# A gather network's dense units: the count ring reloaded in four transfers instead of eight

## The chip, the cores and the metric

One core of one Trainium2 chip runs the kernel. The metric is device time in microseconds of one execution. Three runs of the kernel before took 13,880.21, 13,829.57 and 13,881.59 us; their median is 13,880.21 us.

## The reference, cut to what matters

Four graph layers follow one another on 12,500 nodes of 64 features with 200,000 edges: a graph attention layer, a standard deviation over the neighbours, a GINE layer and a chain of four SAGE layers. Each ends in a residual and a layer norm. All but the attention layer need one thing most of all, a sum over the edges:

```python
messages = jnp.take(x, src, axis=0)
sum_msgs = jax.ops.segment_sum(messages, tgt, num_segments=num_nodes)   # deviation layer; GINE and SAGE alike
x = _layernorm(x + layer(x, edge_index), axis=-1)
```

The destination of an edge is drawn as `12500 * u ** 2`, so low-numbered nodes receive far more edges than high-numbered ones.

## The kernel before

The nodes lie in 98 tiles of 128. After the attention pass ("gat") the kernel counts, for each of the first 49 destination tiles, how many edges lead from every source node to every destination node, and stores this as bf16 tables `counts[t]` in DRAM: 98 blocks of 128 x 128 for each destination tile t, 32 KB a block. Six passes then use the same counts: dev (the deviation), gine, sage1, sage2, sage3 and sage4.

In such a pass the sum over the edges to one dense destination tile is a matrix product, 98 matmuls of one count block by that block's rows of a node table `XP` (three bf16 parts side by side, so 192 columns in gine, sage1 and sage4, 96 in sage2 and sage3, 384 in dev). This is one **dense unit**. The matmuls of line 970 add into PSUM in two halves of 49 blocks. dev's rows are too wide for the table of all 98 source tiles, so dev goes over the 49 destination tiles twice, with 49 source blocks each time: its unit has 49 blocks, in halves of 28 and 21.

The count blocks come through a **ring** of 98 block places in SBUF, the size of one unit of the five later passes; dev uses the first 49 places. The ring is cut into pieces (`PIECES`, line 54). SP reloads a piece for the next unit as soon as TensorE has used it for this one: `load_piece` (line 559 on) waits for `piece_used[j]`, then issues one DMA (line 563) of 128 rows, which counts up `piece_loaded[j]`. TensorE (`dense_unit`) waits for `piece_loaded[j]` ahead of each piece, runs its blocks and counts up `piece_used[j]` with the last one. All reloads go through SP's one queue, in the order of the pieces. VectorE (`take_dense`, lines 1820 to 1831) waits for the last piece of a half, folds its three parts (line 1826) and adds the sum to the accumulator (line 1830); TensorE starts the same half of the next unit after that.

The edges to the other tiles are done in **cold rounds**: GpSimd gathers rows by index (line 657), VectorE builds one-hot matrices (line 1780), TensorE multiplies (line 998), VectorE adds (line 1787). The program spreads the cold rounds over the units: on TensorE the round stands behind the unit it belongs to, and most units have none, so that several units follow each other directly (a burst). dev has its cold rounds in its first half alone. After every seven units VectorE runs a node step (division, norm and the next pass's rows), which lies between that unit's sums and the next ones.

Of the kernel before, what the change touches and what calls it, by code (L numbers as in the profile page):

```python
# [50 lines left out]
ROUND_COLS = SLOTS * C  # L51
TURN_SHARE = (1 << 16) // TB + 1
AHEAD = 5
PIECES = [14, 14, 14, 7] * 2
PIECE_AT = [sum(PIECES[:j]) for j in range(len(PIECES))]
SRC_HALF = TILES // 2
UNIT = (TILES + 1) * LAT
assert STEPS * TB == KT and 2 * STEPS == BLOCKS and sum(PIECES) == TILES and WIDE_ROW % 2 == 0
assert PAIRS * 2 * TB == TILES and SLOTS % 4 == 0 and SLOTS & (SLOTS - 1) == 0 and (N_EDGES - FULL_GROUPS * GE) % C == 0
# [28 lines left out]
def build(nc, x, edge_attr, src_r, dst_r, dst_b, src_c, dst_c, w, out):  # L88
    ctx = ExitStack()
    with ctx:  # L90
# [3 lines left out]
        def sem(name):  # L94
            return ctx.enter_context(nc.semaphore(name))
# [47 lines left out]
        pair_hot, pair_agg, pair_acc = sem("pair_hot"), sem("pair_agg"), sem("pair_acc")  # L143
        piece_loaded = [sem(f"piece_loaded_{j}") for j in range(len(PIECES))]
        piece_used = [sem(f"piece_used_{j}") for j in range(len(PIECES))]
        xp_loaded, dense_read, dense_added = sem("xp_loaded"), sem("dense_read"), sem("dense_added")
# [286 lines left out]
        def pieces_before(k, j):  # L433

            halves = len(PIECES) // 2
            return sum({"dev": 2 * KT if j < halves else 0}.get(p["name"], KT) for p in passes[1:k] if p["parts"] == 3)
# [5 lines left out]
        def pieces_of(k, half):  # L442

            both = range(len(PIECES))
            if passes[k]["name"] == "dev":
                return both[2 * half:2 * half + 2]
            return both[half * len(PIECES) // 2:(half + 1) * len(PIECES) // 2]

        def load_four(eng, spans, s, g):
# [299 lines left out]
        def _(pe):  # L749
# [207 lines left out]
            def dense_unit(k, t, u, srcs):  # L957

                ps = passes[k]
                n = 3 * ps["n"]  # L960
                XP = XP_flat[:, 0:srcs * n].rearrange("p (b w) -> p b w", b=srcs)
                for half in range(2):
                    pe.wait_ge(dense_read, u * 2 + (units_before(k) + half + 1))
                    settle(pe)
                    pieces = pieces_of(k, half)
                    for j in pieces:
                        pe.wait_ge(piece_loaded[j], u * 16 + (16 * pieces_before(k, j) + 16))
                        settle(pe)
                        for b in range(PIECE_AT[j], PIECE_AT[j] + PIECES[j]):
                            last = pe.matmul(ps_dense[half][:, 0:n], RING[:, b, :], XP[:, b, :],  # L970
                                             start=(b == PIECE_AT[pieces[0]]), stop=(j == pieces[-1] and b == PIECE_AT[j] + PIECES[j] - 1))
                        last.then_inc(piece_used[j], 1)
# [343 lines left out]
        def _(ve):  # L1316
# [444 lines left out]
            def pass_dense(k):  # L1761
# [58 lines left out]
                def take_dense(t, u, half):  # L1820

                    done = u * 2 + (units_before(k) + half + 1)
                    j = pieces_of(k, half)[-1]
                    ve.wait_ge(piece_used[j], u + (pieces_before(k, j) + 2))
                    settle(ve)
                    ve.tensor_reduce(DSUM[:, half, 0:n], ps_dense[half][:, 0:3 * n].rearrange("p (q v) -> p v q", q=3), X_AXIS, ALU.add).then_inc(dense_read, 1)  # L1826
                    ve.wait_ge(dense_read, done + 2)
                    settle(ve)
                    a = acc[:, bass.ds(t, 1), :]
                    ve.scalar_tensor_tensor(a, DSUM[:, half, 0:n].unsqueeze(1), FLAG[:, 0:1], a, ALU.mult, ALU.add).then_inc(dense_added, 1)  # L1830
                    ve.wait_ge(dense_added, done)
                    settle(ve)
# [82 lines left out]
```

## Time and profile before

| | |
|---|---|
| median of three runs | 13,880.21 us (13,829.57 to 13,881.59) |
| the profiled execution | 13,861.31 us, span 13,859.5 us |
| TensorE, weight loads | busy 56%, 40% of the span |
| VectorE, ScalarE, GpSimd | busy 36%, 13%, 33% |
| TensorE's granted clock | 0.73 of full speed on average |
| the six passes with dense units | 5,678 to 13,820 us of the span |
| reloads of the ring | 1,764 of 448 KB and 588 of 224 KB |

The attention pass and the building of the counts fill the first 5,660 us or so; the change does not touch them. Busy shares are means over stages with different limits. What a change to the ring is worth is read in the stages that use it: how fast TensorE goes through the blocks there, how fast the DMA engines bring them, and which of the two the other waits for. A timeline row gives start, length, engine, line, operation, how many instructions were merged, and in brackets the engine's idle time before them with what ended it. "issue" means that the profile shows nothing that the engine waited for.

### The profile page before, as it was taken

What the parts mean: (1) busy time and instruction counts of PE and PEld (TensorE: products, weight loads), DVE (VectorE), ACT (ScalarE), POOL (GpSimd) and SP (SyncE); (2) the same over time, 40 slices, a digit from 0 to 9 for tenths busy, and PEclk for the clock granted to TensorE, in tenths of its full rate; (3) what the DMA queues carried; (4) which work ended last, traced back from release to release, by engine and by line L of the source; (5) the groups of instructions that cost most, each with busy time, mean ns of one, the idle gap of its engine ahead of it and who ended that gap; (6) DMA issues with size and microseconds to landing.
All of it is one profiled execution on the core that took longest, in us unless ns stands there. A gap on an engine that the chain in (4) does not pass through costs nothing.

```text
span 13859.5 us, 264936 instructions
## 1 busy us (share of the span) xinstructions
PE 7763.9 (56%) x70314; PEld 5510.5 (40%) x70315; DVE 4955.6 (36%) x13673; ACT 1823.9 (13%) x3608; POOL 4547.2 (33%) x4467
## 2 busy tenths in 40 slices
PE   4776666666736666555684454544443333444455
PEld 3555444444522211233453443444443333333445
DVE  3333433333378777433332222222222222222223
ACT  1222222222212355100000000000000000000000
POOL 3554444333300000344203323233334434333442
PEclk6777777777778889777796666666666665666667
DMA  2333232222211123333464343433444453444445
GB/s 57 70 67 64 63 68 61 62 61 61 55 31 65 83 120 139 129 110 109 139 179 142 127 141 126 164 126 122 143 149 145 151 173 118 146 146 150 142 152 167
DMA packets 973363, 1566.12 MB, mean 113 GB/s; under 512 B 499841, under 2 KB 621441, under 8 KB 966402
## 3 DMA queue, kind: packets, MB, share of 16 engines
q1 hardware_dynamic: 485762, 1244.14, 25.6%
q0 software_dynamic: 150016, 196.43, 7.7%
q10 hardware_dynamic: 337280, 122.87, 3.5%
q14 instruction: 283, 2.32, 0.1%
q8 instruction: 22, 0.36, 0.0%
HBM read 1337.91 MB, written 225.00 MB: 113 GB/s over the span
## 4 chain that ended last, share of the span: by engine, by line
PE 34%; issue 22%; another core or an unknown queue 18%; DVE 13%; DVEq 8%; DMA 4%; ACT 1%; SPq 0%; ACTq 0%; POOL 0%
PE ps_turn L970 14%; PE ps_out L818 5%; PE ps_turn L926 3%; DMA ARENA<-counts 3%; PE ps_pair L818 2%; PE ps_pair L998 2%; DVE onehots L1780 2%; PE ps_turn L791 2%; DVE ARENA L1700 1%; DVE ARENA L1698 1%; DVEq L1794 1%; PE ps_pair L853 1%; PE ps_turn L729 1%; PE ps_out L733 1%
## 5 line engine op out<-in xcount | busy, mean ns | idle before, releaser
L970 PE MATMUL ps_turn<-ARENA 128*128 128x192 bf16 (+2 forms) x28812 | 2890.8, 265 | 1002.1 <-issue 618.7
L970 PEld LDWEIGHTS ps_turn<-ARENA 128*128 128x128 bf16 x28812 | 2348.0, 107 | 1539.8 <-issue 1237.0
L657 POOL DMA_INDIRECT ARENA<-table_sage,idx x1920 | 1903.2, 991 | 3183.0 <-DVE idx L1775 2636.3
L657 POOL DMA_INDIRECT ARENA<-table_gat,idx x1568 | 1676.7, 1069 | 2031.3 <-DMA idx<-src_r 1554.9
L998 PE MATMUL ps_pair<-ARENA,onehots 128*128 128x64 bf16 (+2 forms) x12168 | 837.6, 228 | 2663.1 <-DVE ARENA L1787 1534.8
L998 PEld LDWEIGHTS ps_pair<-ARENA,onehots 128*128 x12168 | 686.5, 117 | 2820.4 <-issue 2818.4
L926 PE MATMUL ps_turn<-ARENA 128*128 128x392 bf16 (+1 forms) x4204 | 1064.6, 359 | 676.9 <-DVE ARENA L1700 388.6
L657 POOL DMA_INDIRECT ARENA<-table_dev,idx x480 | 472.9, 985 | 2120.6 <-DVE idx L1775 1971.9
L1698 DVE TENSOR_SCALAR ARENA<-ARENA 128x784 bf16<-128x784 f16 (+1 forms) x2102 | 1009.1, 480 | 361.0 <-issue 232.6
L1826 DVE TENSOR_REDUCE DSUM<-ps_turn 128x64 f32<-128x192 f32 (+2 forms) x686 | 265.1, 386 | 2398.6 <-PE ps_turn L970 1909.4
L1780 DVE SCALAR_TENSOR_TENSOR onehots<-DST,TBASE,COL 128x512 f32 x1014 | 762.4, 752 | 662.1 <-issue 662.1
L1787 DVE TENSOR_TENSOR ARENA<-ARENA,ps_pair x1056 | 231.5, 219 | 2114.5 <-remote 1631.5
L657 POOL DMA_INDIRECT ARENA<-table_gine,idx x480 | 475.6, 991 | 1418.7 <-DVE idx L1775 1281.0
L926 PEld LDWEIGHTS ps_turn<-ARENA 128*128 128x128 bf16 (+1 forms) x4204 | 337.1, 101 | 1404.1 <-issue 1359.3
L791 PE MATMUL ps_turn<-ZEROS 128*128 128x128 bf16 x6762 | 642.3, 237 | 378.7 <-issue 321.5
L1132 ACT ACTIVATE ARENA<-ps_turn 128x784 f32 x784 | 645.7, 824 | 1084.4 <-PE ps_turn L926 1084.0
L791 PEld LDWEIGHTS ps_turn<-ZEROS 128*128 128x128 bf16 x6762 | 475.8, 106 | 544.1 <-issue 513.1
L818 PE MATMUL ps_out<-ARENA,onehots 128*128 128x320 f32 x1568 | 649.1, 572 | 2.9 <-issue 2.7
L818 PE MATMUL ps_pair<-ARENA,onehots 128*128 128x320 f32 x1568 | 588.6, 528 | 6.0 <-issue 5.9
L1074 ACT ACTIVATE tmp<-COL,dst_in 128x128 bf16<-128x128 f32 x1568 | 501.0, 390 | 257.2 <-issue 257.2
L1700 DVE TENSOR_SCALAR ARENA<-ARENA 128x128 bf16<-128x128 f16 (+1 forms) x2102 | 522.8, 249 | 0.0
L1086 ACT ACTIVATE bigT<-ps_turn 128x896 f32<-128x896 f32 (+1 forms) x42 | 38.4, 915 | 3550.8 <-PE ps_turn L722 3040.2
(296 smaller groups left out, 6584.7 us busy)
## 6 DMA issues: line engine op xcount, KB each, us to landing
ARENA<-counts SPq DMA_DIRECT2D x1764, 448.0 KB
counts<-ARENA SPq DMA_DIRECT2D x49, 3136.0 KB, 9.0
ARENA<-counts SPq DMA_DIRECT2D x588, 224.0 KB
ARENA<-dst_b SPq DMA_DIRECT2D x393, 256.0 KB
ARENA<-edge_attr ACTq DMA_DIRECT2D x392, 128.0 KB
ARENA<-table_sage,idx POOLq DMA_INDIRECT x1920
ARENA<-table_gat,idx POOLq DMA_INDIRECT x1568
nodes_dev<-table_rows ACTq DMA_DIRECT2D x14, 672.0 KB
```

The costliest lines, as they stand in the source:

```text
L657: pool.indirect_dma_start(ps["buf"][:, s, c, 0:ps["row"]], None, ps["table"][:, :], bass.IndirectOffsetOnAxis(idx[:, s, c:c + 1], 0)).then ...
L791: pe.matmul(ps_fill, ZERO[:, :], ZERO[:, :], start=True, stop=True)
L818: last = pe.matmul(sums[:, 0:MSGW if gat else n], lhs, rhs, start=(c == 0 and q == 0), stop=(c == C - 1 and q == parts - 1))
L926: last = pe.matmul(ps_turn[:, at:at + WIDE_ROW // 2], marks[:, 0:P], marks[:, P + q * (WIDE_ROW // 2):P + (q + 1) * (WIDE_ROW // 2)], star ...
L970: last = pe.matmul(ps_dense[half][:, 0:n], RING[:, b, :], XP[:, b, :], start=(b == PIECE_AT[pieces[0]]), stop=(j == pieces[-1] and b == PI ...
L998: last = pe.matmul(sums, hot[:, c * P:(c + 1) * P], buf[:, s, c, q * n:(q + 1) * n], start=(c == 0 and q == 0), stop=(c == C - 1 and q == 2))
L1074: act.activation(distance[:, c * P:(c + 1) * P], COL[:, :], ACT.Abs, scale=-1.0, bias=dst_in[:, s % 2, c:c + 1]).then_inc(hot_distance, 1)
L1132: act.activation(to[:, :, c * CHUNK:(c + 1) * CHUNK].rearrange("p (q b) v -> p q b v", q=2), sums.rearrange("p q (b v) -> p q b v", v=CHUN ...
L1698: ve.tensor_scalar(marks[:, P:P + WIDE_ROW], IOTA16, BASES[:, bass.ds(q, 1)], KEY_pad[:, bass.ds(j, 1)], ALU.add, ALU.is_equal).then_inc(r ...
L1700: ve.tensor_scalar(marks[:, 0:P], COL16, AKEY_pad[:, bass.ds(j, 1)], None, ALU.is_equal).then_inc(ready, 1)
L1780: return ve.scalar_tensor_tensor(ring, DST[:, bass.ds(cols, C)].unsqueeze(2).broadcast_to([P, C, P]), TBASE[:, bass.ds(t, 1)], COL[:, :].u ...
L1826: ve.tensor_reduce(DSUM[:, half, 0:n], ps_dense[half][:, 0:3 * n].rearrange("p (q v) -> p v q", q=3), X_AXIS, ALU.add).then_inc(dense_read, 1)
```

## The change

The pieces become 28, 21, 28 and 21 blocks in place of 14, 14, 14, 7, 14, 14, 14 and 7. There are then four transfers for each unit of 98 blocks (896 and 672 KB) and two for a unit of dev. The second edit keeps dev's halves at 28 and 21 blocks: pieces 0 and 1 before were one half, now piece 0 is. Everything else that depends on the pieces (semaphores, waits, the halves of 49 blocks) follows from the list.

```diff
-PIECES = [14, 14, 14, 7] * 2
+PIECES = [28, 21] * 2
...
             both = range(len(PIECES))
             if passes[k]["name"] == "dev":
-                return both[2 * half:2 * half + 2]
+                return both[half * len(PIECES) // 4:(half + 1) * len(PIECES) // 4]
             return both[half * len(PIECES) // 2:(half + 1) * len(PIECES) // 2]
```

## Rows read from the trace of the kernel before

**Rows 1.** The page, part 4: the chain that ended last, by engine.

```profile
PE 34%; issue 22%; another core or an unknown queue 18%; DVE 13%; DVEq 8%; DMA 4%; ACT 1%; SPq 0%; ACTq 0%; POOL 0%
```

**Rows 2.** L970 by stretch: dev, sage2. Busy PE, PEld; clock, DMA share, GB/s.

```profile
5678.00:6838.00 1160.00, 462.00 (x2401) 250.55 (x2400) 0.71 0.38 111
6864.00:7331.00 467.00, 407.90 (x2401) 239.71 (x2401) 0.93 0.60 177
...
10180.00:11292.00 1112.00, 320.49 (x4802) 280.59 (x4802) 0.64 0.46 154
```

**Rows 3.** Groups by shape, 5600 us to the end: busy, mean | idle, releasers.

```profile
L970 PE MATMUL ps_turn<-ARENA 128*128 128x192 bf16 x14406 | 1395.3, 262 | 354.8 <-issue 312.4 <-DVE DSUM L1826 40.7 <-DMA ARENA<-counts 0.2
L970 PE MATMUL ps_turn<-ARENA 128*128 128x384 bf16 x4802 | 870.4, 346 | 204.6 <-DVE DSUM L1826 130.1 <-issue 58.5 <-DMA ARENA<-counts 15.7
...
L970 PE MATMUL ps_turn<-ARENA 128*128 128x96 bf16 x9604 | 625.1, 230 | 442.7 <-issue 247.8 <-DMA ARENA<-counts 158.0 <-DVE DSUM L1826 35.0
```

**Rows 4.** Timeline of TensorE, dev's second half (three of eight rows).

```profile
6879.81 58.53 PE L970 MATMUL ps_turn<-ARENA 128*128 128x384 bf16 x343 [5.63 <-DVE DSUM L1826]
...
7015.16 57.44 PE L970 MATMUL ps_turn<-ARENA 128*128 128x384 bf16 x343 [8.85 <-DVE DSUM L1826]
...
7281.94 49.20 PE L970 MATMUL ps_turn<-ARENA 128*128 128x384 bf16 x294 [8.87 <-DVE DSUM L1826]
```

**Rows 5.** Timeline of TensorE in sage2, units that directly follow each other.

```profile
11264.43 0.76 PE L970 MATMUL ps_turn<-ARENA 128*128 128x96 bf16 x14 [0.64 <-DMA ARENA<-counts]
11265.56 0.76 PE L970 MATMUL ps_turn<-ARENA 128*128 128x96 bf16 x14 [0.37 <-DMA ARENA<-counts]
11266.69 1.06 PE L970 MATMUL ps_turn<-ARENA 128*128 128x96 bf16 x21 [0.37 <-DMA ARENA<-counts]
11268.88 1.45 PE L970 MATMUL ps_turn<-ARENA 128*128 128x96 bf16 x28 [1.14 <-DMA ARENA<-counts]
...
11276.88 1.43 PE L970 MATMUL ps_turn<-ARENA 128*128 128x96 bf16 x28 [1.14 <-DMA ARENA<-counts]
```

**Rows 6.** L970 by stretch: after a gap in dev, then in sage2.

```profile
7015.20:7018.20 3.00, 3.00 (x10) 0.50 0.66 205
7018.40:7021.40 3.00, 3.00 (x20) 1.00 0.32 67
11252.00:11291.00 39.00, 24.88 (x478) 1.00 1.04 404
```

**Rows 7.** Timeline of TensorE in gine, two units of a burst.

```profile
8683.57 8.24 PE L970 MATMUL ps_turn<-ARENA 128*128 128x192 bf16 x98 [0.19 <-issue]
8691.99 8.26 PE L970 MATMUL ps_turn<-ARENA 128*128 128x192 bf16 x98 [0.17 <-issue]
```

**Rows 8.** Timeline in dev: the block behind a piece, SP's issue.

```profile
6984.53 0.98 PE L970 MATMUL ps_turn<-ARENA 128*128 128x384 bf16 x5
...
6984.94 0.35 SPq L563 DMA_DIRECT2D ARENA<-counts  x1
```

**Rows 9.** The same reload in slices of 0.25 us: clock, DMA share, GB/s.

```profile
6985.50:6985.75 0.25, 0.25 (x4) 1.00 0.08 29
...
6987.50:6987.75 0.25, 0.25 (x3) 1.00 0.68 272
6987.75:6988.00 0.25, 0.25 (x4) 1.00 0.09 29
```

**Rows 10.** Timeline of TensorE, a burst in dev's first half.

```profile
6364.67 21.78 PE L970 MATMUL ps_turn<-ARENA 128*128 128x384 bf16 x133 [0.40 <-issue]
```

**Rows 11.** Timeline in gine, all engines, the first unit after a cold round.

```profile
7460.56 4.16 PE L970 MATMUL ps_turn<-ARENA 128*128 128x192 bf16 x25 [1.36 <-issue]
...
7467.88 0.24 PE L970 MATMUL ps_turn<-ARENA 128*128 128x192 bf16 x1 [1.85 <-issue]
...
7468.39 0.95 POOL L657 DMA_INDIRECT ARENA<-table_gine,idx  x1 [0.30 <-issue]
...
7471.78 0.35 SPq L563 DMA_DIRECT2D ARENA<-counts  x1
```

**Rows 12.** The page, part 5: the blocks of L970, busy | idle.

```profile
L970 PE MATMUL ps_turn<-ARENA 128*128 128x192 bf16 (+2 forms) x28812 | 2890.8, 265 | 1002.1 <-issue 618.7
```

## The prediction

> **What bounds the kernel now.** I read the page first, for which engine carries the chain that ended last: TensorE 34%, and 22% time in which an engine waited for nothing the profile shows [rows 1]. No single engine is full, so the change has to be priced stage by stage. The second view is the table of stretches, one per stage that uses the count ring [rows 2]. The reader should compare clock and DMA share there: the second half of dev runs TensorE nearly at its upper clock (0.93) with the DMA engines 60% busy, the others alternate bursts of dense units with cold rounds. The third view, the groups of L970 by shape, says where TensorE already waits for the ring [rows 3]: 158.0 us before blocks of 96 columns (sage2, sage3), 15.7 us before those of 384 columns (dev), 0.2 us before those of 192 columns (gine, sage1, sage4). So today the ring costs something in two stages only. The timelines then give one unit's rhythm in each kind of stage.
>
> In dev's second half TensorE runs seven units of 49 blocks back to back in about 58 us, then waits 8.8 us for VectorE's node step, and so on to a last run of six [rows 4]; those seven waits are all it waits for. The last run, 294 blocks in 49.20 us, gives the block: about 0.163 us after its slow beginning, 7.96 us a unit. In sage2, TensorE waits at nearly every piece [rows 5]: pieces 4, 5 and 6 start 1.13 us apart, which is the ring's arrival and not TensorE, with the DMA engines full (share 1.04, 404 GB/s) [rows 6]. In gine a unit takes 8.25 us with under 0.2 us to the next [rows 7]: TensorE sets the pace, but the ring's 8.0 us a unit (below) is close behind.
>
> **What the change does in dev, where it costs.** dev uses 49 blocks of the ring: pieces of 14, 14, 14 and 7 today, of 28 and 21 afterwards. Nothing is computed differently; what changes is when a place comes free and how much comes back at once. Today, while one piece is reloaded, 35 blocks or more are there to work on. Afterwards the first piece is free only after 28 blocks, and 21 blocks, 21 x 0.163 = 3.4 us, are all that TensorE has until it needs that piece again.
>
> How long the reload takes: TensorE starts the block behind a piece at 6984.53 and SP issues the reload at 6984.94, 0.41 us later [rows 8]. Its bytes are over soon after 6987.75, the slice from 6987.75 to 6988.00 having only 0.09 of the engines' time left [rows 9]: 2.8 to 3.1 us, say 3.05, from issue to the last byte of 448 KB, with that transfer alone in the queue. Twice the size adds what 448 KB cost in a full stream, 1.13 us less about 0.07 fixed (worked out below), so 1.06. From the last byte to TensorE's next block no row shows the time; the nearest is the 0.41 us from TensorE's block to SP's issue, also one semaphore. I take 0.41, with 0 and 0.8 as bounds. Sum: 0.41 + 3.05 + 1.06 + 0.41 = 4.93 us, against 3.4 us of cover: TensorE stands **1.5 us** before each unit that directly follows another (bounds 1.1 and 1.9). The second piece, 21 blocks, has 28 blocks (4.6 us) and the wait itself as cover, about 6.1 us against some 4.4: nothing more is lost there.
>
> How often: in the second half, six runs of seven units and one of six [rows 4]. Of the six transitions in a run of seven the last leads into the unit that TensorE has ready before the 8.8 us gap; a delay there is hidden by VectorE's node step. So 5 in each of seven runs, 35 x 1.5 = **53 us**. Behind TensorE's wait stand the unit's 49 blocks, in the first half also the cold round; VectorE, which adds the unit's sums and then works the round or the node step, waits for both and moves with them. In the first half 27 transitions are direct; in three the last 21 blocks run so slowly that the reload is covered. One run of 133 blocks stands for the pattern [rows 10]. 24 transitions at 1.4, as some of the units end slower, make **34 us**. The cold round behind a burst starts later by the whole of it on TensorE and VectorE alike.
>
> A rule of the Trainium skill bears on the reload's length. The trace shows a lone 448 KB taking about 3 us and a stream of them 1.13 us each [rows 5, 9]. The page "DMA: Bandwidth & Descriptors", section "Anatomy of one DMA", gives a fixed 2.0 us for each DMA plus its bytes at 436 GB/s, fitted on GpSimd's path. By that, as an estimate, 28 blocks (0.92 MB) land in 4.1 us, and 35 + 24 waits of some 1.1 us would make 65 us where I have 87. The trace agrees on the lone transfer; in the stream the fixed part does not add up.
>
> **sage2 and sage3.** The ring is late there now, so two things change. The four transfers fewer: units follow every 8.0 us [rows 5]; with six pieces of 14 at 1.13 that leaves about 0.6 for each piece of 7, so 0.53 per 7 blocks and some 0.07 fixed per transfer. Afterwards 14 x 0.53 + 4 x 0.07 = 7.7 us, 0.27 less. About 65 units of the two passes directly follow another: 65 x 0.27 = 18 us gained. Against it, the first reload of a burst starts 14 blocks later, and behind the last landing 21 blocks are left to do where there were 7. At 0.042 us a block (21 blocks in 1.06 us, of which 0.2 is the tail of one [rows 5]) that is 2 x 14 x 0.042 = 1.2 us in each of 30 bursts, 36 us. Net **+18 us**, bounds -18 (the loss is hidden) and +36 (no gain).
>
> **gine, sage1, sage4.** One reload of 28 blocks is back 0.41 + 3.05 + 1.06 + 0.41 = 4.9 us after its place came free, and 70 blocks of 0.084 us cover 5.9 us: hidden when the queue is empty, by 1 us. Where gathers or earlier reloads hold the queue, the burst is late by up to 14 blocks, 1.18 us; there are 49 bursts, so 0 to 58 us. I take **+8 us**, near the lower end, as the row of today's waits there is 0.2 us [rows 3].
>
> **The rest.** SP issues 1,176 transfers fewer and TensorE passes about half as many piece waits. Both were off the path: SP waits for places, and blocks follow each other at an unchanged pace over a piece's border [rows 4]. I price them at nothing; if they counted, they would be a gain. The first load of each pass waits for the same last blocks and is covered by node steps and table loads. No queue gets a new order.
>
> **Sum.** 53 + 34 + 18 + 8 = 113 us. The profiled execution took 13,861.31 us (its span is 13,859.5 us, 1.8 us less), so the forecast is about **13,975 us**, 0.8% slower. The median of the three runs, 13,880.21, stands 19 us higher; on that base it would be 13,993.
>
> **Rivals.**
>
> *Each wait also drops TensorE's clock (slower still).* After the 8.8 us gaps TensorE runs at 0.50: 10 blocks in 3 us, then 20 in 3 us [rows 6]. If the new waits of 1.5 us did the same, each would cost about 10 blocks x 0.16 = 1.6 us more, 59 x 1.6 = 95 us: 14,070. Against it: in sage2 TensorE waits 1.1 us between units and some 0.4 us between pieces, and the clock stays at 1.00 [rows 5, 6]. The Trainium skill, "TensorE: Matmul & The Clock Gate", section "HAM oscillation", describes this very loop, waits for DMA between groups of matmuls that throw the clock back each time. No row here shows it for waits this short.
>
> *Most of it is hidden (no change that can be told).* dev's first half is full of waits that end when the gathers do, and its 34 us may go into them; sage2 and sage3 then keep only part of the loss. The second half has no such cover. 53 + 0 - 10 = 43: 13,905. It decides if the cold rounds start no later although TensorE's burst ends later.
>
> *Ring transfers cause the stalls behind the cold rounds (faster).* In the first unit after a cold round TensorE crawls, up to 2 us to a block, while GpSimd gathers [rows 11]; such time is most of the 618.7 us of "issue" before L970's blocks [rows 12]. If the ring's transfers and SP's issues brought it about, half as many might take half of it away: 113 - 309, so about 13,665. It decides from 190 us on, a third of those waits. Against it: SP issues its first reload of that unit at 7471.78, after the crawl from 7464 to 7471 is over [rows 11]; no ring transfer is issued inside it. A skill rule is on its side in sum: "DMA: Bandwidth & Descriptors", section "Bandwidth", asks for DMAs of at least 1 MiB.
>
> That the change does not do what it says is no case: dev's half takes pieces 0 and 1, blocks 0 to 48, as before.
>
> **How the numbers follow.** My forecast has 0.68, with 13,930 to 14,030 as its own range; the clock rival 0.10; hidden 0.17; faster 0.05. About 0.5% (69 us) is what a measurement of this kernel can tell from no change. Of the forecast 0.06 lies under that. So slower 0.62 + 0.10 = 0.72, same 0.06 + 0.17 = 0.23, faster 0.05. The range: the lower bounds sum to 59 x 1.1 - 18 + 0 = 47 us, the upper ones to 59 x 1.9 + 36 + 58 = 206 us, 13,908 to 14,067. The runs lie 32 us under to 20 us over the profiled one, which I allow for in part, and the clock rival should be inside: 13,890 to 14,080.
>
> **What would show it.** In dev's second half the runs of 343 blocks should last about 67 us instead of 58, broken by six waits "DMA ARENA<-counts" of 1.1 to 1.9 us, and the gaps of 8.8 us shrink by one such wait. Waits of over 3 us, or 0.50 in the clock between them, speak for the first rival. Blocks of 192 columns should get few waits of this kind. sage2's units should follow each other in 7.7 us. I am wrong if two transfers of 28 and 21 blocks return faster than one of 14 does now, or if the crawl behind the cold rounds changes.

## The result, and the profile after

| | before | after |
|---|---|---|
| median | 13,858.56 us | 13,990.67 us |
| profiled execution | 13,861.31 us | 13,976.17 us (span 13,974.4) |
| reloads of the ring | 1,764 of 448 KB, 588 of 224 KB | 588 of 896 KB, 588 of 672 KB |

The changed kernel takes 1.0092 of the time before, with an interval of 1.0077 to 1.0107: 0.9% slower. (Ratios and intervals are the recorded estimates, here and below; the two medians alone would make 1.0095.) The two profiled executions are 114.9 us apart, the two medians 132; the forecast, worked out on the profile, had 113.

The page of the kernel after, part 4 (the chain that ended last, by engine) and the L970 row of part 5:

```profile
issue 30%; PE 29%; another core or an unknown queue 13%; DVE 12%; DVEq 7%; DMA 7%; ACT 1%; ACTq 0%; SPq 0%; POOL 0%
...
L970 PE MATMUL ps_turn<-ARENA 128*128 128x192 bf16 (+2 forms) x28812 | 2920.7, 267 | 1176.1 <-issue 623.1
```

Beside [rows 1], TensorE's share of the chain has fallen from 34% to 29%, that of DMA has risen from 4% to 7%, and the time in which an engine waited for nothing the profile shows from 22% to 30%. Beside [rows 12], L970's idle time has grown from 1,002.1 to 1,176.1 us, and the part called "issue" has hardly moved, 618.7 to 623.1 us. That part holds the crawl behind the cold rounds, so half as many ring transfers did not shorten the crawl.

The table of stretches of the kernel after, L970 alone, one row per pass (dev's two halves, gine, sage1, sage2, sage3, sage4): start and end, length, busy time of PE, clock, DMA share, GB/s. It answers to [rows 2].

```profile
5666.00:6846.00 1180.00, 462.52 (x2400) 0.73 0.36 109
6872.00:7397.00 525.00, 414.08 (x2401) 0.95 0.49 157
7423.00:8832.00 1409.00, 476.92 (x4802) 0.67 0.41 134
8910.00:10228.00 1318.00, 458.07 (x4800) 0.68 0.42 139
10288.00:11409.00 1121.00, 319.63 (x4802) 0.63 0.45 153
11449.00:12687.00 1238.00, 299.55 (x4800) 0.63 0.41 141
12754.00:13935.00 1181.00, 487.39 (x4802) 0.70 0.48 153
```

The same view of the kernel before for gine, sage1, sage3 and sage4:

```profile
7358.00:8733.00 1375.00, 463.77 (x4800) 0.66 0.42 138
8813.00:10119.00 1306.00, 452.59 (x4802) 0.67 0.42 141
11332.00:12579.00 1247.00, 304.11 (x4798) 0.62 0.42 140
12645.00:13820.00 1175.00, 478.34 (x4802) 0.69 0.47 154
```

The reader subtracts the lengths: dev's first half +20 (1,160 to 1,180), its second half +58 (467 to 525), gine +34, sage1 +12, sage4 +6, sage2 +9, sage3 -9. Together that is 130; the passes also begin 12 us earlier, at 5,666, though nothing of the change lies ahead of them, and the gaps between them are 3 us shorter. Half of the loss is in one stage of half a millisecond. The 12 us show how far a single stretch of one profile can be trusted.

The groups of L970 by shape, 5,600 us to the end (busy, mean, idle time and who ended it), as in [rows 3]:

```profile
L970 PE MATMUL ps_turn<-ARENA 128*128 128x192 bf16 x14406 | 1423.6, 264 | 421.4 <-issue 305.0 <-DMA ARENA<-counts 81.7 <-DVE DSUM L1826 33.5
L970 PE MATMUL ps_turn<-ARENA 128*128 128x384 bf16 x4802 | 877.5, 345 | 279.5 <-DMA ARENA<-counts 132.4 <-DVE DSUM L1826 93.6 <-issue 53.4
...
L970 PE MATMUL ps_turn<-ARENA 128*128 128x96 bf16 x9604 | 619.6, 233 | 475.2 <-issue 264.8 <-DMA ARENA<-counts 189.5 <-DVE DSUM L1826 19.0
```

Waits for the ring ("DMA ARENA<-counts") rise at 192 columns from 0.2 to 81.7 us, at 384 from 15.7 to 132.4, at 96 from 158.0 to 189.5. Not all of this lengthens the kernel: the sum rises by 230 us, the time by about half of that.

The timeline of TensorE in dev's second half, with one of SP's issues behind it, as in [rows 4]:

```profile
7038.17 10.21 PE L970 MATMUL ps_turn<-ARENA 128*128 128x384 bf16 x49 [7.05 <-DVE DSUM L1826]
7049.94 8.12 PE L970 MATMUL ps_turn<-ARENA 128*128 128x384 bf16 x49 [1.55 <-DMA ARENA<-counts]
7059.55 8.12 PE L970 MATMUL ps_turn<-ARENA 128*128 128x384 bf16 x49 [1.49 <-DMA ARENA<-counts]
7069.08 8.12 PE L970 MATMUL ps_turn<-ARENA 128*128 128x384 bf16 x49 [1.41 <-DMA ARENA<-counts]
...
7054.89 3.75 SPq L563 DMA_DIRECT2D ARENA<-counts  x2
```

Units that followed each other without a stop now start 9.6 us apart, and each waits 1.4 to 1.6 us for the ring. The gap for the node step is 7.05 us here, where it was 8.8. SP issues the reload of the 28 blocks at 7054.89 (the first of the two issues in the last row), and TensorE works with it at 7059.55, 4.66 us later. By the trace's semaphore events the last of its landing signals comes at 7059.42, so 4.53 us are the transfer and 0.13 the start of the block.

What L970's instructions waited for in the kernel after (us, times): dev's second half, then its first half.

```profile
  DMA ARENA<-counts: 61.7, 41
  DVE DSUM L1826: 49.2, 7
...
  DMA ARENA<-counts: 70.7, 28
...
  DVE DSUM L1826: 44.4, 7
```

The same view of the kernel before, first half, then second half:

```profile
  DVE DSUM L1826: 71.1, 8
...
  DMA ARENA<-counts: 15.7, 3
...
  DVE DSUM L1826: 59.0, 7
```

The second half has gained 41 waits of 1.50 us, 61.7 in all, and had none before. The node gaps gave back 59.0 - 49.2 = 9.8. The idle time is counted from a block's modelled end, 0.33 us after its start, while blocks follow each other every 0.163; so each wait delays the next unit by 0.16 more than its row says: 61.7 + 41 x 0.16 - 9.8 = 58.5, the 58 of the stretches.

The clock over five of these units, in the table of stretches:

```profile
7049.90:7097.90 48.00, 40.61 (x245) 1.00 0.52 167
```

The granted clock stays at its upper level (1.00) through waits of 1.5 us. What the Trainium skill describes in "TensorE: Matmul & The Clock Gate", section "HAM oscillation", that waits for DMA between groups of matmuls throw the clock back, is not seen in this stretch.

### The profile page after: what moved, and what is told of

It reads as the page before. It is cut to its first block, busy times and chain, and to the rows that moved or that the text cites. A ratio compares the mean times of both kernels' runs of the same rounds, so it can differ in the third digit from the quotient of the medians.

```text
span 13974.4 us, 259091 instructions
## 1 busy us (share of the span) xinstructions
PE 7797.5 (56%) x70314; PEld 5507.2 (39%) x70315; DVE 4956.9 (35%) x13673; ACT 1824.0 (13%) x3608; POOL 4555.1 (33%) x4467
## 4 chain that ended last, share of the span: by engine, by line
issue 30%; PE 29%; another core or an unknown queue 13%; DVE 12%; DVEq 7%; DMA 7%; ACT 1%; ACTq 0%; SPq 0%; POOL 0%
PE ps_turn L970 9%; DMA ARENA<-counts 6%; PE ps_out L818 5%; PE ps_turn L926 3%; PE ps_pair L818 2%; PE ps_turn L791 2%; PE ps_pair L998 2%; DVE onehots L1780 2%; DVE ARENA L1698 1%; DVE ARENA L1700 1%; PE ps_pair L853 1%; DVEq L1794 1%; PE ps_turn L729 1%; DVEq L1705 1%
## 5 line engine op out<-in xcount | busy, mean ns | idle before, releaser
L970 PE MATMUL ps_turn<-ARENA 128*128 128x192 bf16 (+2 forms) x28812 | 2920.7, 267 | 1176.1 <-issue 623.1
L970 PEld LDWEIGHTS ps_turn<-ARENA 128*128 128x128 bf16 x28812 | 2358.4, 107 | 1732.6 <-issue 1434.2
```

## The experiments

Ratios are to the kernel before on the same chip. Two chips were used: on one the kernel before took 13,624 to 13,640 us, on the other 13,876.5 us. The first eight kernels ran on the faster one.

**dev's pieces undone, and dev alone.** In both, dev and the later passes have piece lists and semaphores of their own; the first load of gine then waits for dev's last pieces.

dev's pieces undone:

```diff
-PIECES = [28, 21] * 2
+DEV_PIECES = [14, 14, 14, 7]
+REST_PIECES = [28, 21, 28, 21]
```

> dev keeps the pieces of 14, 14, 14 and 7 blocks, the five later passes have 28, 21, 28 and 21. Theory: dev's loss is dev's own (a place comes free too late for a lone reload) and simply adds to what the other passes lose. Then dev's second half is back at about 467 us with no DMA wait, and the waits before blocks of 192 and 96 columns stay as in the changed kernel, about 80 and 190 us; time about 13,910 us, 0.4% over the kernel before. Rival: the new waits outside dev are hidden and dev carries the whole loss; then this kernel takes 13,860 to 13,870 us, no slower than before.

dev alone:

```diff
-PIECES = [28, 21] * 2
+DEV_PIECES = [28, 21]
+REST_PIECES = [14, 14, 14, 7, 14, 14, 14, 7]
```

> dev has pieces of 28 and 21 blocks, the later passes keep 14, 14, 14 and 7. Theory: about 58 us in dev's second half and 20 to 35 us in its first, so about 13,940 us, 0.6% over the kernel before; some 132 us of DMA wait before blocks of 384 columns, under 1 us before those of 192. Rival (dev carries the whole loss): about 13,990 us, 0.9%.

| kernel | ratio | interval | ring waits at 192, 384, 96 columns, us | dev's second half, us |
|---|---|---|---|---|
| dev's pieces undone | 1.0039 | 1.0024 to 1.0054 | 81.1, 16.7, 189.4 | 466 |
| dev alone | 1.0073 | 1.0048 to 1.0098 | 0.6, 127.6, 158.0 | 524 |

Each part carries its own waits and leaves the other's untouched. By these two ratios about two thirds of the loss are dev's.

**When a place comes free, and when the blocks are used.** The changed kernel differs in three things at once: a place is released in groups of 28 and 21 blocks, TensorE uses the blocks in such groups, and one transfer brings the group. Three kernels keep the eight small transfers of before and take over only the first, only the second, or both.

Late release, where SP waits until TensorE is through both pieces of a pair:

```diff
-                sp.wait_ge(piece_used[j], t + (before + 1))
+                sp.wait_ge(piece_used[j | 1], t + (before + 1))
```

Late use, where TensorE waits for both pieces of a pair ahead of the first:

```diff
+                        if j % 2 == 0:
+                            pe.wait_ge(piece_loaded[j + 1], u * 16 + (16 * pieces_before(k, j + 1) + 16))
                         pe.wait_ge(piece_loaded[j], u * 16 + (16 * pieces_before(k, j) + 16))
```

> Transfers as in the kernel before (14, 14, 14 and 7 blocks, eight a unit), but a place is given back only as late as in the changed kernel: SP waits for the use of the second piece of each pair before it reloads the first. Theory: it is the late release that costs. dev: a lone reload of 14 blocks instead of 28 is 1.1 us shorter, so a wait of about 0.5 us where the changed kernel has 1.6; 25 to 30 us in dev. Before blocks of 192 columns the waits stay near 80 us. Time about 13,930 us. Rival: it is the size of the transfers that costs outside dev, a large one landing only when its last engine is done; then the waits before 192 columns fall to under 15 us and the time is about 13,885 us.

> The transfers of before, each issued as early as before; only TensorE waits ahead of an even piece for the next piece as well, so it uses blocks in the groups of the changed kernel. Theory: the time from release to landing against the cover decides, and here a place is released early, so only the last 14 of 28 count: 0.4 + 3.05 + 0.4 = 3.9 us against 3.4 us of cover, about 0.5 us for each direct unit in dev; dev's second half some 485 us, hardly a wait at 192 columns (under 20 us), the whole 1.002 to 1.004. Rival (the changed kernel loses because TensorE has to wait for a whole large group): dev's second half near 520 us and some 80 us of ring waits at 192 columns, the whole 1.008.

> Eight transfers as before, but released in the groups of the changed kernel and used in its groups too: all that is left out of the change is the size of one transfer. Theory (release and use in large groups make the loss): as the changed kernel, 1.009 of before, dev's second half about 520 us, ring waits at 192 columns near 80 us. Rival (the large transfer itself is slower, its 16 engines running apart and the last one counting): dev's second half about 500 us, ring waits at 192 columns under 30 us, the whole 1.006 to 1.007.

| kernel | ratio | interval | ring waits at 192, 384, 96 columns, us | dev's second half, us |
|---|---|---|---|---|
| late release | 1.0073 | 1.0048 to 1.0098 | 9.7, 61.4, 170.8 | 489 |
| late use | 1.0052 | 1.0033 to 1.0071 | 12.1, 67.0, 204.9 | 488 |
| both | 1.0163 | 1.0139 to 1.0187 | 64.2, 136.8, 214.0 | 524 |

L970's blocks of 192 columns in the kernel with late release:

```profile
L970 PE MATMUL ps_turn<-ARENA 128*128 128x192 bf16 x14406 | 1399.5, 262 | 328.4 <-issue 293.6 <-DVE DSUM L1826 22.6 <-DMA ARENA<-counts 9.7
```

and in the one with late use (there the blocks have line 972):

```profile
L972 PE MATMUL ps_turn<-ARENA 128*128 128x192 bf16 x14406 | 1390.9, 261 | 327.3 <-issue 281.6 <-DVE DSUM L1828 31.3 <-DMA ARENA<-counts 12.1
```

Either one alone costs dev's second half a good 20 us and leaves the 192-column passes nearly free of ring waits. Only the two together bring dev's 524 us and 64 us of waits at 192 columns. So the large transfer is not needed for the loss. What costs is the whole way from the last block used of a group to the first block used of its reload, and at 192 columns there is room for half of it.

Three expectations missed. Late release alone was to keep some 80 us of waits at 192 columns and has 9.7. That is the number its rival named, but the rival's cause, the size of the transfer, does not hold: small transfers with both edits have 64.2. Late use met its 485 us in dev's second half and its few waits at 192 columns, but its total lies above the 1.002 to 1.004 expected. And the total with both went well past the 1.009 expected; what that says of the eight transfers is seen below, beside the changed kernel. The 500 us in dev's second half that an effect of size was to give were not met.

The totals separate less clearly than the waits. Late release alone costs 0.73%, about 100 us, and late use alone 0.52%, about 71, far more than dev's second half accounts for; added they make 1.25%, against 1.63% for both. No profile of the kernel before was taken on this chip. Beside the kernel with six transfers below, which is level with it, the stretch from the first to the last dense block is 54 us longer with late release, 85 with late use and 204 with both (7,996 us against 8,051, 8,082 and 8,201). Where the rest of the two single losses lies is not shown.

**dev's pieces nearly equal.** dev's pieces are 25 and 24 blocks, all else is as before.

```diff
+DEV_PIECES = [25, 24]
+REST_PIECES = [14, 14, 14, 7, 14, 14, 14, 7]
```

> dev's two pieces are 25 and 24 blocks in place of 28 and 21; the five later passes keep 14, 14, 14, 7 twice. Theory (reload of a piece against the blocks that cover it): the first reload is 3 blocks shorter (3 x 0.076 = 0.2 us) and has 3 blocks more beside it (3 x 0.163 = 0.5 us), so the wait of a unit that directly follows another falls from the 1.6 us measured at 28 and 21 to about 0.9 us; dev's second half takes 467 + 35 x 0.9 = 498 us, the 384-column waits for the ring about 70 us, the whole about 1.0035 of before. Rival (a transfer of some 0.8 MB costs its wait whatever lies beside it): the wait stays at 1.6 us, dev's second half at 524 us, the whole at 1.007.

Measured: 1.0047 (1.0030 to 1.0063), dev's second half 500 us, ring waits at 384 columns 83.6 us, somewhat more than expected. What L970 waited for in that half (us, times):

```profile
  DVE DSUM L1837: 52.0, 7
  DMA ARENA<-counts: 31.9, 41
```

There are again 41 waits, of 31.9 / 41 = 0.78 us where 28 and 21 blocks give 1.50. With the 0.16 us above that is 0.94 from unit to unit, where 0.9 was expected. Moving three blocks from the reload to its cover took 0.72 us off the wait, and the working of the forecast has 0.2 + 0.5; with a fixed price for a transfer it would have stayed.

**Six transfers.** Pieces of 14, 14 and 21 blocks in every pass: the last piece of a half is merged, the first are not.

```diff
+DEV_PIECES = [14, 14, 21]
+REST_PIECES = [14, 14, 21, 14, 14, 21]
```

> Pieces of 14, 14 and 21 blocks: three transfers in dev, six a unit later. Theory (late release): dev's first piece has 35 blocks of cover (5.7 us against a reload of 3.9), its last one 28 blocks (4.6 us against some 4.4): no or little wait, dev as before. Later passes: first reload as early as before, so under 15 us of DMA wait before 192 columns; sage2 and sage3 gain two transfers a unit and lose 14 blocks of tail a burst, which cancel. Time 13,855 to 13,880 us, not to be told from the kernel before. Rival (size): the 21-block pieces bring half of the changed kernel's waits back, 40 us before 192 columns, about 13,900 us.

Measured: 1.0012 (0.9998 to 1.0026), ring waits 6.9 us at 192 columns, 25.9 at 384 and 153.3 at 96, dev's second half 470 us. Two transfers fewer for each unit are neither a loss nor a gain that can be told.

**Two places for dev's second half.** With the changed kernel's transfers, dev's units use the lower and the upper half of the ring in turn. The upper half lies on dev's gather buffers, so this is open to its second half alone, which gathers nothing; its first half was not tried.

```diff
+                                half_ring = RING[:, bass.ds(sp.snap(place, min_val=0, max_val=SRC_HALF), SRC_HALF), :]
...
+                                sp.reg_alu(place, place, SRC_HALF, ALU.bitwise_xor)
...
-                            last = pe.matmul(ps_dense[half][:, 0:n], RING[:, b, :], XP[:, b, :],
+                            last = pe.matmul(ps_dense[half][:, 0:n], ring[:, b, :], XP[:, b, :],
```

> The changed kernel's transfers everywhere, but in dev's second half units use the two halves of the ring in turn, so that a piece is reloaded while TensorE works on a whole other unit. Theory (the cover is what lacks): the waits between direct units of dev's second half go, which then takes 467 us or a little less in place of 525; the ring waits at 384 columns fall by about 55 us, the rest stays; the whole is about 0.4% under the changed kernel, 1.005 of before. Rival (size of the transfers, whatever the cover): dev's second half stays above 500 us and the whole at 1.009.

Measured: 1.0098 (1.0081 to 1.0115). dev's second half came down to 469 us, as expected, and the 384-column waits to 73.0 us, but the total was not at the expected 1.005. The changed kernel had not run on this chip, so whether something was lost elsewhere could not be said. The next comparison has both.

**The changed kernel beside three of its variants**, all on the chip where before takes 13,876.5 us.

> The changed kernel itself, beside the three that follow, as the shares of the parts add up to more than its 1.0092 so far. If the parts are additive here too: the kernel with dev's pieces undone (1.004) and dev alone (1.007) make 1.011. If 1.0092 holds on every chip: 1.009, and the two-places kernel's 1.0098 would then mean that the 56 us that dev's second half gives back are lost elsewhere.

> The kernel with dev's pieces undone once more, beside the changed one: theory 0.55% to 0.7% under the changed kernel, from dev alone (dev's halves together 70 to 95 us shorter), the later passes alike. Rival: within 0.3% of it, dev's waits being given back later.

> The small transfers released and used in the changed kernel's groups once more, beside the changed one: theory (a transfer less saves some 0.07 us where the engines are full, and a part of a microsecond where the queue is empty) 0.2% to 0.5% over the changed kernel, ring waits before 96 columns some 25 us longer than its. Rival (size makes no difference): equal within 0.15%.

> The changed kernel's transfers with two places for dev's second half once more, beside the changed one: theory 0.4% under the changed kernel (56 us of dev's second half, nothing given back). Rival: equal within 0.15%, the saved 56 us being lost elsewhere.

| kernel | median, us | ratio | interval | dev's halves, us |
|---|---|---|---|---|
| the change | 14,018.22 | 1.0094 | 1.0081 to 1.0108 | 1,185 and 524 |
| dev's pieces undone | 13,908.53 | 1.0024 | 1.0012 to 1.0037 | 1,161 and 467 |
| small transfers, large groups | 14,060.90 | 1.0125 | 1.0109 to 1.0140 | 1,201 and 528 |
| two places in dev's second half | 13,963.43 | 1.0052 | 1.0038 to 1.0065 | 1,209 and 468 |

The change repeats its 1.009. Two places give back 14,018.22 - 13,963.43 = 55 us of it, the length of the second half's loss (524 - 468 = 56). Not every stretch agrees so well: in the same pair of profiles dev's first half, which both kernels run alike, is 24 us longer with two places, and the later passes make up for it. What L970 waited for in dev's second half with two places (us, times), and one of its runs in TensorE's timeline:

```profile
  DVE DSUM L1851: 59.4, 7
```

```profile
7008.94 51.36 PE L992 MATMUL ps_turn<-ARENA 128*128 128x384 bf16 x301 [9.30 <-DVE DSUM L1851]
```

No wait for the ring is left; 301 blocks run through in 51.36 us where the changed kernel stops at every unit. With dev's pieces undone, 0.70% of 13,876.5, 97 us, are gone by the ratios (110 by the medians); by the stretches it is 57 + 24 = 81.

Then the size of a transfer at the same groups. L970's blocks by shape and the stretches of sage2 and sage3, in the changed kernel:

```profile
L970 PE MATMUL ps_turn<-ARENA 128*128 128x192 bf16 x14406 | 1414.2, 263 | 412.0 <-issue 291.5 <-DMA ARENA<-counts 82.8 <-DVE DSUM L1826 36.4
...
L970 PE MATMUL ps_turn<-ARENA 128*128 128x96 bf16 x9604 | 615.8, 233 | 466.6 <-issue 251.4 <-DMA ARENA<-counts 187.6 <-DVE DSUM L1826 26.3
```

```profile
10322.00:11448.00 1126.00, 317.80 (x4801) 0.63 0.44 152
11487.00:12724.00 1237.00, 297.66 (x4802) 0.63 0.40 142
```

and with small transfers (line 972):

```profile
L972 PE MATMUL ps_turn<-ARENA 128*128 128x192 bf16 x14406 | 1407.3, 262 | 402.8 <-issue 306.5 <-DMA ARENA<-counts 57.9 <-DVE DSUM L1828 36.1
...
L972 PE MATMUL ps_turn<-ARENA 128*128 128x96 bf16 x9604 | 636.4, 237 | 485.3 <-issue 246.8 <-DMA ARENA<-counts 216.2 <-DVE DSUM L1828 21.7
```

```profile
10338.00:11471.00 1133.00, 320.49 (x4802) 0.63 0.45 151
11510.00:12795.00 1285.00, 315.55 (x4802) 0.61 0.41 136
```

At 96 columns, where the DMA engines are the bound, eight transfers wait 216.2 us and four 187.6; sage2 and sage3 together take 2,418 us against 2,363, and before they took 1,112 + 1,247 = 2,359. (On the faster chip the two passes take 2,376 us with small transfers in large groups, 2,339 with dev's pieces undone and 2,332 with dev alone.) At 192 columns the small ones wait less, 57.9 against 82.8. In sum the large transfer is worth 0.3% at these groups: 1.0125 against 1.0094. It is a gain by itself, and smaller than what the groups cost.

The rhythm of a settled burst, in which several units have already followed each other, shows the same. With small transfers in large groups, the last burst of sage2 has its units 8.00 us apart:

```profile
11439.80 1.35 PE L972 MATMUL ps_turn<-ARENA 128*128 128x96 bf16 x28 [1.20 <-DMA ARENA<-counts]
...
11447.80 1.35 PE L972 MATMUL ps_turn<-ARENA 128*128 128x96 bf16 x28 [1.20 <-DMA ARENA<-counts]
```

That is the 8.0 us of the kernel before [rows 5]. With large transfers a settled burst has 7.68, as the next section shows for sage3. The advice of the Trainium skill, "DMA: Bandwidth & Descriptors", section "Bandwidth", to use DMAs of at least 1 MiB, points the same way as far as the transfer alone is concerned.

On the faster chip the same two kernels stand at 1.0098 and 1.0163 in place of 1.0052 and 1.0125, and dev alone and dev's pieces undone add up to 1.0112. So the losses seem larger there by 0.15% to 0.5%. The changed kernel itself was not run on it, and the cause is open.

## Why the forecast was right, and where it was not

**dev's second half** (53 us): right. The wait was put at 1.5 us with bounds of 1.1 and 1.9. The profile's idle time is 1.50, which with the 0.16 above makes 1.66 from unit to unit, the figure to compare. The way from SP's issue to TensorE's next block was put at 3.05 + 1.06 + 0.41 = 4.52 us and is 4.66; its split differs, 4.53 to the last landing signal and 0.13 behind it. (The fixed 2.0 us and the rate of 436 GB/s in the Trainium skill, "DMA: Bandwidth & Descriptors", section "Anatomy of one DMA", give an estimate of 4.1 us for the same bytes up to their landing, 0.4 under the trace.) The stretch grew by 58 us; on the slower chip it grew by 57, of which two places take 56 away. The run of 25 and 24 blocks shows that it is the difference of reload and cover, as worked out.

**dev's first half** (34 us): the size was about right, the reason only in part. There are 28 waits with 70.7 us, 2.5 each and not 1.4, and why they are longer here is not shown. That is 55 us more than before, of which the stretch shows 20 in one pair of profiles and 24 in the other, and the ratios leave 97 - 57 = 40. The waits for VectorE fell from 71.1 to 44.4 us, so about half of the new waits stand where TensorE would have waited anyway. The forecast counted every one of its 24 waits in full. The rival that all of it is hidden is refuted.

**gine, sage1, sage4** (8 us, bounds 0 and 58): mis-sized. The forecast said that a reload of 28 blocks is back after 4.5 us, plus 0.41 to its issue, and that 70 blocks cover 5.9. With an empty queue dev's reload was back as fast (4.66). The timeline of the last burst of gine, with SP's issue of the first piece:

```profile
8794.78 8.32 PE L970 MATMUL ps_turn<-ARENA 128*128 128x192 bf16 x98 [1.47 <-DMA ARENA<-counts]
8805.05 8.34 PE L970 MATMUL ps_turn<-ARENA 128*128 128x192 bf16 x98 [1.95 <-DMA ARENA<-counts]
8814.61 8.24 PE L970 MATMUL ps_turn<-ARENA 128*128 128x192 bf16 x98 [1.23 <-DMA ARENA<-counts]
8823.97 8.24 PE L970 MATMUL ps_turn<-ARENA 128*128 128x192 bf16 x98 [1.12 <-DMA ARENA<-counts]
...
8797.59 0.35 SPq L563 DMA_DIRECT2D ARENA<-counts  x1
```

The reload issued at 8797.59 serves TensorE at 8805.05, after 7.46 us. By the trace's semaphore events the 672 KB issued before it, at 8793.54, landed only at 8800.27, 2.7 us after the next issue; the two share the engines. The first pieces of the next two units, issued at 8807.88 and 8817.35, took 6.73 and 6.62 us, again with the transfer ahead of them still under way. In the burst each unit waits 1.1 to 2.0 us, where [rows 7] had 0.2. The whole machine in this stretch, and in sage2's last burst (the last three values are clock, DMA share and GB/s):

```profile
8788.00:8832.00 44.00, 38.24 (x457) 37.24 (x454) 6.67 (x20) 0.00 (x0) 0.00 (x0) 1.00 0.93 333
11360.00:11409.00 49.00, 30.92 (x584) 28.21 (x580) 6.56 (x25) 0.00 (x0) 0.00 (x0) 0.93 0.98 383
```

and gine's last burst in the kernel before:

```profile
8691.00:8733.00 42.00, 41.59 (x498) 40.62 (x497) 7.15 (x22) 0.00 (x0) 0.00 (x0) 1.00 1.03 400
```

The ring's queue needs 8.0 us for a unit and TensorE 8.25, and before the change the DMA engines were already full in this burst (1.03, 400 GB/s). The queue was not empty at any of the three issues named, and "hidden by 1 us" was worked out for the one case that this burst does not have. The lateness was also put once in each burst. It comes with unit after unit: gine, sage1 and sage4 have 24, 34 and 23 waits for the ring, 81.7 us in all. The three passes grew by 34 + 12 + 6 = 52 us, near the upper bound. With dev's pieces undone the ratio leaves 0.24%, 33 us (17 to 51), for all five later passes (0.39%, 53 us, on the faster chip), so the term was 25 to 45 us too low.

**sage2 and sage3** (+18 us net; 36 lost, 18 gained): the two stretches together did not change, which is inside the bounds. The step to 7.7 us for a unit held in one burst and not in another. TensorE's timeline in sage3's last burst, and the burst in the table of stretches (the last three values as above):

```profile
12665.36 1.35 PE L970 MATMUL ps_turn<-ARENA 128*128 128x96 bf16 x28 [1.13 <-DMA ARENA<-counts]
...
12673.04 1.35 PE L970 MATMUL ps_turn<-ARENA 128*128 128x96 bf16 x28 [1.13 <-DMA ARENA<-counts]
```

```profile
12650.00:12687.00 37.00, 23.60 (x488) 1.00 1.02 420
```

Units start 7.68 us apart, and the engines bring 420 GB/s where [rows 6] had 404. In sage2, for which the forecast named this sign, the last burst did not get there:

```profile
11394.13 2.51 PE L970 MATMUL ps_turn<-ARENA 128*128 128x96 bf16 x49 [1.33 <-DMA ARENA<-counts]
...
11402.57 2.47 PE L970 MATMUL ps_turn<-ARENA 128*128 128x96 bf16 x49 [2.12 <-DMA ARENA<-counts]
```

Its units start 8.4 to 8.9 us apart, and the engines bring 383 GB/s over the burst. What keeps a burst from the faster rhythm is not shown. Both halves of the net are real and larger than put: against small transfers the fewer ones gain 2,418 - 2,363 = 55 us in the two passes, and the large groups cost 2,418 - 2,359 = 59 (37 and 44 on the faster chip). They cancel.

**The rivals.** No drop of the clock: 1.00 through the waits of dev's second half. The crawl is unchanged: 623.1 us against 618.7. Hidden anyway: refuted by the kernel with dev's pieces undone and by the two places.

Term by term, forecast against stretches: 53 and 58, 34 and 20, 8 and 52, 18 and 0; together 113 and 130, less the 15 us of earlier start and shorter gaps. So one term held, one was 44 us too low and two were 14 and 18 too high; the last 15 us lie outside the passes. That the profiled execution came out within 2 us of the forecast is luck: the errors of the terms and those 15 us nearly cancel. The medians are 19 us further apart than forecast.

## What to carry to other kernels

A buffer that is reloaded piece by piece is priced by the way from the last use in a piece to the first use of its reload, against the work that lies in between; merging pieces lengthens the first and shortens the second. Take the reload's length in the state in which the loop runs: in gine's burst the piece before it is still in the queue, and 4.7 us become 6.6 to 7.5. Fewer, larger transfers are a gain where the engines are full (7.68 us a unit against 8.00), which the large groups took back here. Whether a buffer with a second place everywhere would keep the gain is not shown: two places in dev's second half only brought it back to the 468 us that it took before. No kernel run here beat the one before; the six transfers are level with it.

## What the runs showed that was not expected

The slack of the ring holds one lateness and not two, as far as the waits show: late release and late use cost dev's second half 22 us and 21 us alone and 57 us together, and the 192-column passes 10 and 12 us of ring waits alone and 64 together. In the whole time, 0.73% and 0.52% alone and 1.63% together, the effect is weaker. The forecast had summed the two along one path without asking how much of each was free.

The same edit did not cost the same share on both chips, though the waits in the traces agree: dev's second half took 468 to 469 us with two places on either, and the totals stood at 1.0052 and 1.0098.
